# Transposed first products in tokenizer, FFN and mixture, gating and routed sums on DVE, and across-heads outputs placed by products

**Profiler page.** How to read it: one execution, slowest core, us unless ns; L and a number is a source line. 1 busy time by engine, 2 the same in 40 slices (tenths; PEclk the granted TensorE clock), 3 DMA queues, 4 the chain that set the end, 5 groups by cost and what they waited for, 6 DMA issues and landing times.

```text
span 150.4 us, 2130 instructions; the slowest of 8 cores (146.7 to 150.4 us)
## 1 busy us (share of the span) xinstructions
PE 133.7 (89%) x778; PEld 80.1 (53%) x778; DVE 72.4 (48%) x201; ACT 48.3 (32%) x126; POOL 32.9 (22%) x48
## 2 busy tenths in 40 slices
PE   5598897999899999896599897989999999999990
PEld 4254563537634665585378664434564665564350
DVE  0001653500574104598712667864467939945603
ACT  3001441351473341211220226245431831631320
POOL 8210200100100001346300391060014303501701
PEclk9999999999999999999956999999999999999998
DMA  4999999999999999999984000010001001000000
GB/s 110 194 310 344 335 337 316 348 341 333 339 291 307 341 330 352 341 326 352 292 191 109 21 0 0 14 40 10 0 0 53 11 2 49 10 4 0 0 0 20
DMA packets 7243, 25.47 MB, mean 169 GB/s; under 512 B 1317, under 2 KB 2425, under 8 KB 5881
## 3 DMA queue, kind: packets, MB, share of 16 engines
q1 hardware_dynamic: 6800, 25.11, 52.7%
q10 hardware_dynamic: 434, 0.24, 0.9%
HBM read 24.61 MB, written 0.07 MB: 164 GB/s over the span
## 4 chain that ended last, share of the span: by engine, by line
PE 61%; DVE 18%; issue 8%; DMA 4%; POOL 4%; ACT 3%; POOLq 0%; SPq 0%; DVEq 0%; ACTq 0%
PE f_bank L509 7%; PE a_bank L509 6%; PE a_bank L674 5%; PE f_bank L860 5%; DMA w<-in_weights 4%; PE f_bank L877 4%; PE a_bank L548 2%; POOL rstd L438 2%; PE a_bank L630 2%; PE f_bank L526 2%; PE a_bank L526 2%; DVE stats L1218 2%; PE s_bank L522 2%; PE s_bank L844 2%; PE a_bank L825 2%
## 5 line engine op out<-in xcount | busy, mean ns | idle before, releaser
L438 POOL TENSOR_TENSOR rstd<-var_eps,minus_half 72x1 f32<-72x1 f32 x14 | 8.1, 583 | 99.3 <-DVE var_eps L1220 93.1
L877 PE MATMUL f_bank<-w,hid 128*72 128x256 f32 x64 | 15.5, 382 | 0.0
L1218 DVE BATCH_NORM_STATS2 stats<-a_bank 72x6 f32<-72x256 f32 x4 | 1.7, 428 | 24.2 <-PE a_bank L674 8.4
L509 PE MATMUL a_bank<-w,xt 128*72 128x256 f32 (+1 forms) x40 | 12.8, 444 | 0.5 <-ACT xt L1026 0.5
L860 PE MATMUL f_bank<-w,x 128*72 128x512 f32 x24 | 11.0, 597 | 0.2 <-ACT x L1135 0.2
L509 PE MATMUL f_bank<-w,xt 128*72 128x512 f32 (+1 forms) x28 | 10.2, 505 | 0.9 <-DVE xt L1237 0.6
L877 PEld LDWEIGHTS f_bank<-w,hid 128*72 128x72 f32 x64 | 8.6, 143 | 3.8
L674 PE MATMUL a_bank<-w,scratch 128*72 128x256 f32 x36 | 8.3, 380 | 0.1
L509 PEld LDWEIGHTS a_bank<-w,xt 128*72 128x72 f32 x40 | 5.8, 153 | 4.4 <-issue 2.8
L993 ACT ACTIVATE z<-centred,rstd 72x128 f32<-72x128 f32 x5 | 2.0, 402 | 18.3 <-POOL rstd L438 18.3
L548 PE MATMUL a_bank<-w,scratch 128*72 128x256 f32 x12 | 5.6, 640 | 2.5 <-DMA w<-in_weights 2.5
(11 more groups left out here) (264 smaller groups left out, 260.3 us busy)
## 6 DMA issues: line engine op xcount, KB each, us to landing
w<-in_weights SPq DMA_DIRECT2D x10, 1024.0 KB, 25.2
w<-in_weights SPq DMA_DIRECT2D x6, 768.0 KB, 20.3
w<-in_weights SPq DMA_DIRECT2D x8, 512.0 KB, 17.0
w<-in_weights SPq DMA_DIRECT2D x12, 256.0 KB, 16.8
w<-in_residuals SPq DMA_DIRECT2D x1, 1440.0 KB
w<-w SPq DMA_DIRECT2D x18, 36.0 KB
kc<-in_constants SPq DMA_DIRECT2D x1, 279.0 KB, 6.8
scratch<-in_patches ACTq DMA_DIRECT2D x3, 72.0 KB, 5.8
```

The source lines that it names most:

```text
L438: nc.gpsimd.tensor_tensor(rstd[:, n:n + 1], var_eps[:, n:n + 1], minus_half[:], ALU.pow).then_inc(rstd_ready, 1)
L509: last = nc.tensor.matmul(o, lhs[:, k], weight(name, k, n, cols), start=start and k == 0, stop=stop and k == kn - 1)
L877: product = nc.tensor.matmul(o, hid[:, k], weight(f"e{e}_down", k, D, slice(0, D)), start=k == 0 and not last, stop=k == FB - 1)
L1218: step(v.bn_stats(stats[:], src))
```

**Starting point.**

| what | before |
|---|---|
| measured time | 153.09 us (152.76 to 153.42) |
| profiled execution, its own time | 152.75 us |
| span of its slowest core | 150.4 us |
| spans of the eight cores | 146.7 to 150.4 us |
| TensorE busy | 133.7 us (89%) |
| DVE, ACT, POOL busy | 72.4, 48.3, 32.9 us |
| share of the ending chain: PE, DVE, issue | 61%, 18%, 8% |
| HBM read | 24.61 MB |
| tokenizer's sum taken by DVE | at 14.85 us |
| first FFN's last product done | at 37.7 us |
| mixture's last product done | at 57.8 us |
| exponential of the across-heads softmax done | at 69.0 us |
| across-heads attention's sum done | at 81.7 us |
| span ends | at 150.4 us |

**Reference program.**

```python
h = silu(patches @ W1 + b1) @ W2 + b2                 # tokenizer, 768 -> 256 -> 256
h = h + linear_attention_block(layernorm(h))          # with an exact-gelu FFN, 256 -> 1024 -> 256
x = layernorm(h)                                      # mixture
shared = sum over 2 experts:  gelu(x @ up_s) @ down_s           # 256 -> 128 -> 256
gate   = softmax(x @ router) kept for its top 4 of 16
h = h + shared + sum over 16: (gelu(x @ up_r) * gate_r) @ down_r
x = layernorm(h)                                      # attention across the 16 heads of one token
Q, K, V = x @ Wq + bq, x @ Wk + bk, x @ Wv + bv       # each [token, 16 heads, 16]
out = softmax(Q K^T / 4) V                            # [token, head, 16], mixed into rows of 256
h = h + out @ Wo + bo
h = h + four gated encoder layers (layernorm(h))      # attention and 1024-wide FFN each, top 2 per image
```

**Change tried.**

- **Tokenizer.** The first weight comes in two parts instead of three and is the stationary operand, so that the product has features on partitions; bias and SiLU follow from PSUM. Only the identity part of the constants is loaded early; biases go through ACT's queue.
- **First FFN.** The same form in eight blocks of 128 features, with three blocks ahead of the second product; the bias is ACT's.
- **Mixture.** The same form for each of 18 experts, six ahead. The 2 shared experts sum in `total`; each routed one gets its own half bank, and DVE multiplies it by its gate and adds it to `h` in SBUF.
- **Across heads.** The queries of the replicated rest are projected a quarter each; DVE and POOL take four of eight products each, for keys and for values. The result is multiplied with a 0/1 group mask, and small products with loaded 0/1 matrices (`mix_at`) place it in `xt`'s layout in one bank, followed by one copy.
- **Order of loads.** `res_rows` is sent ahead of the fourth expert's weights, and both wait for the mixture; POOL adds `bias1` and `bias2` earlier.
- `stay_warm` counts change.

Long removed stretches are cut here; the functions above have them.

```diff
-WARM = {"load": 4, "norm0": 1, "norm1": 4, "norm2": 6, "heads": 8, "rest": 5, "pieces": 1, "rows": 2, "back": 2,
+WARM = {"load": 12, "half": 0, "norm0": 1, "y": 4, "norm1": 8, "norm2": 6, "heads": 12, "rest": 8, "back": 2,
...
+def mix_places():
+    first = np.zeros((P, 2, HALVES, IMG, 2, SPAN), np.float32)
+    for p in range(P):
+b, i, s = p // FIRST, p % FIRST // TOK, p % FIRST % TOK
+for odd in range(2):
+    first[p, odd, (odd + s // GROUP) % HALVES, i, b, (s + GROUP * odd) // (2 * GROUP)] = 1
+    rest = np.zeros((P, HALVES, IMG, 2 * TOK), np.float32)
+    for p in range(P):
+at = TOK * (p // REST) + FIRST - TOK + p % REST
+rest[p, at // GROUP % HALVES, IMG - 1, at // (2 * GROUP)] = 1
+    return np.concatenate([first.reshape(P, -1), rest.reshape(P, -1)], axis=1)
...
+    sp.dma_start(kc[:, K_IDENT:K_BLOCK], constants[:, K_IDENT:K_BLOCK]).then_inc(ident_dma, 16)
+    for _ in range(2):
+        load(next(names))
+    sp.dma_start(kc[:, K_BLOCK:], constants[:, K_BLOCK:]).then_inc(shape_dma, 16)
     for dst, src in ((rt, router), (gt, gate), (be2_rows, be2)):
         sp.dma_start(dst[:], src).then_inc(gates_dma, 16)
     for name in names:
         if name == f"e{EXPERTS - 1}_qkv":
-            sp.wait_ge(sum_full, 3)
+            sp.wait_ge(sum_full, 4)
+            sp.dma_start(res_rows.rearrange("p a b c -> p (a b c)"),
+                         residuals.rearrange("a b c -> (a b c)").partition_broadcast(T)).then_inc(residual_dma, 16)
         load(name)
-    sp.wait_ge(sum_full, 4)
-    sp.dma_start(res_rows.rearrange("p a b c -> p (a b c)"),
-                 residuals.rearrange("a b c -> (a b c)").partition_broadcast(T)).then_inc(residual_dma, 16)
...
+    cube = [P, HALF - SUMMED, HEADS, HD]
     pool.wait_ge(q_copied, 1)
     pool.wait_ge(first_copied, 1)
-    nc.gpsimd.tensor_tensor(heads_prod[:, a], q_sb[:, a].unsqueeze(2).to_broadcast(cube),
+    nc.gpsimd.tensor_tensor(heads_prod[:, on_pool], q_sb[:, on_pool].unsqueeze(2).to_broadcast(cube),
                             k_sb.unsqueeze(1).to_broadcast(cube), ALU.mult).then_inc(pool_products, 1)
     pool.wait_ge(first_copied, 2)
     pool.wait_ge(heads_exp, 1)
-    for a in (slice(VALUE_SHARE, PART), slice(PART, HALF)):
-        cube = [P, a.stop - a.start, HD, HEADS]
-        nc.gpsimd.tensor_tensor(heads_prod[:, a], hs[:, a].unsqueeze(2).to_broadcast(cube),
-                                v_sb.unsqueeze(1).to_broadcast(cube), ALU.mult).then_inc(pool_products, 1)
+    nc.gpsimd.tensor_tensor(heads_prod[:, on_pool], hs[:, on_pool].unsqueeze(2).to_broadcast(cube),
+                            v_sb.unsqueeze(1).to_broadcast(cube), ALU.mult).then_inc(pool_products, 1)
+    pool.wait_ge(residual_dma, 16)
+    nc.gpsimd.tensor_tensor(bias1, bias1, bias2, ALU.add).then_inc(bias1_ready, 1)
...
-    stay_warm(a_bank[1], "load")
-    for k in range(KP):
...
+    stay_warm(f_bank[0], "load")
+    tok_bank = [a_bank[1], a_bank[0]]
+    pe.wait_ge(patch_dma, 16)
+    for part in range(W1_PARTS):
+        wait_weight(f"tok_w1{part}")
+        for c in range(C):
+            for k in range(KW * part, KW * (part + 1)):
+                last = nc.tensor.matmul(tok_bank[c][:, 0:T], w[:, D * k + P * c:D * k + P * (c + 1)], xp[:, k],
+                                        start=k == 0, stop=k == KP - 1)
+            if part == W1_PARTS - 1:
+                last.then_inc(tok_full, 1)
+        if part < W1_PARTS - 1:
+            stay_warm(f_bank[0], "half")
     pe.wait_ge(row_dma, 16)
     pe.wait_ge(first_row_set, 1)
     add_bias(total, "tok_b2")
-    pe.wait_ge(ident_dma, 16)
-    pe.wait_ge(tok_copied, 1)
-    transpose_tokens(a_bank[1], z).then_inc(tok_t_full, 1)
...
-    def ffn_up(b, k):
-        last = nc.tensor.matmul(up_bank[b][0:T, :], xt[:, k], weight("l0_up", k, FF, slice(BANK * b, BANK * (b + 1))),
...
+    def ffn_up(j):
+        if j >= len(ffn_bank):
+            pe.wait_ge(hid_ready, j - len(ffn_bank) + 1)
+        for k in range(C):
+            last = nc.tensor.matmul(ffn_bank[j % len(ffn_bank)][:, 0:T],
+                                    weight("l0_up", k, FF, slice(P * j, P * (j + 1))), xt[:, k],
+                                    start=k == 0, stop=k == C - 1)
+        last.then_inc(up_full, 1)
+    def ffn_down(j):
+        pe.wait_ge(hid_ready, j + 1)
+        return nc.tensor.matmul(total, hid[:, j], weight("l0_down", j, D, slice(0, D)),
+                                start=False, stop=j == FB - 1)
+    lead = 3
+    for j in range(lead):
+        ffn_up(j)
     add_residual(total, h[:])
     wait_weight("l0_down")
-    ffn_down(0, 2)
-    ffn_transpose(1)
-    ffn_down(2, FB).then_inc(sum_full, 1)
+    for j in range(FB):
+        if j + lead < FB:
+            ffn_up(j + lead)
+        last = ffn_down(j)
+    last.then_inc(sum_full, 1)
...
-    moe_bank = [f_bank[0], f_bank[1], f_bank[2], a_bank[4], a_bank[0]]
-    for g, (_, n) in enumerate(UP_GROUPS):
+    def moe_up(e):
+        g, j = divmod(e, PER_BANK)
+        _, n = UP_GROUPS[g]
         wait_weight(f"moe_up{g}")
-        project(moe_bank[g][0:T, 0:n * P], xt, f"moe_up{g}", n * P, slice(0, n * P)).then_inc(moe_up_full, 1)
-    moe_t_bank = [a_bank[1], a_bank[3], f_bank[0], f_bank[1], f_bank[2]]
...
+        if e % 2 == 0 and e >= 6:
+            pe.wait_ge(moe_gelu, e // 2 - 2)
+        for k in range(C):
+            last = nc.tensor.matmul(f_bank[e // 2 % 3][:, T * (e % 2):T * (e % 2 + 1)],
+                                    weight(f"moe_up{g}", k, n * P, slice(P * j, P * (j + 1))), xt[:, k],
+                                    start=k == 0, stop=k == C - 1)
+        if e % 2:
+            last.then_inc(moe_up_full, 1)
+    def moe_down(e):
+        g, j = divmod(e, PER_BANK)
+        r = e - SHARED
         wait_weight(f"moe_down{g}")
-        pe.wait_ge(moe_t_ready, g + 1)
-        for j in range(n):
...
+        pe.wait_ge(moe_gelu, e // 2 + 1)
+        if r in (6, ROUTED - 2):
+            pe.wait_ge(router_exp, 1)
+        if 8 <= r < ROUTED - 2 and r % 2 == 0:
+            pe.wait_ge(routed_summed, r - 6)
+        if r == ROUTED - 2:
+            pe.wait_ge(routed_summed, 8)
+        product = nc.tensor.matmul(total if r < 0 else routed_place(r), act_t[:, e],
+                                   weight(f"moe_down{g}", j, D, slice(0, D)),
+                                   start=r >= 0, stop=r >= 0 or e == SHARED - 1)
+        if e == SHARED - 1:
+            product.then_inc(shared_full, 1)
+        elif r == ROUTED - 1:
+            product.then_inc(sum_full, 1)
+        elif r >= 0 and (r % 2 or r == ROUTED - 2):
+            product.then_inc(routed_full, 1)
+    ahead = 6
+    for e in range(ahead):
+        moe_up(e)
+    for e in range(MOE):
+        if e + ahead < MOE:
+            moe_up(e + ahead)
+        moe_down(e)
...
-    qk_rest, v_rest = s_bank[:, 1], f_bank[0][:, 0:D]
-    add_bias(qk_rest, "l1_qkv_b", slice(0, 2 * D))
+    k_rest, q_rest_bank, v_rest = s_bank[:, 1, 0:D], f_bank[0][:, 0:D // 4], f_bank[0][:, 0:D]
+    quarters = [(slice(P // 4 * n, P // 4 * (n + 1)), slice(D // 4 * n, D // 4 * (n + 1))) for n in range(4)]
+    add_bias(k_rest, "l1_qkv_b", slice(D, 2 * D))
     norm_transposed()
     wait_weight("l1_qkv")
     t.more(norm_t_ready, C)
...
         last = project(q_first[r], x_first[:, :, r], "l1_qkv", 3 * D, f, start=False)
     last.then_inc(heads_full, 1)
+    pe.wait_ge(residual_ready, 4)
+    for r, f in quarters:
+        nc.tensor.matmul(q_rest_bank[r], first_row[:, r], row[:, rowat["l1_qkv_b"]][:, f], start=True, stop=False)
     pe.wait_ge(rest_ready, C)
-    project(qk_rest, x_rest, "l1_qkv", 3 * D, slice(0, 2 * D), start=False).then_inc(heads_full, 1)
+    for k in range(C):
+        for r, f in quarters:
+            nc.tensor.matmul(q_rest_bank[r], x_rest[:, k, r], weight("l1_qkv", k, 3 * D, f),
+                             start=False, stop=k == C - 1)
+    project(k_rest, x_rest, "l1_qkv", 3 * D, slice(D, 2 * D), start=False).then_inc(heads_full, 1)
...
-    stay_warm(a_bank[3], "heads")
-    pieces = heads_t.rearrange("p (h r j) -> p h r j", h=PARTS, j=PIECES)
...
     pe.wait_ge(rest_out, 1)
-    nc.tensor.transpose(f_bank[0][0:HD, 0:P], heads_o[:, HALF], ident(slice(0, P), P)).then_inc(heads_t_full, 1)
-    stay_warm(a_bank[4], "rest")
...
+    for f in range(HALVES):
+        nc.tensor.matmul(mixed[P // 2 * f:P // 2 * (f + 1)], omask_rest.rearrange("p g d -> p (g d)"), at_rest[:, f],
+                         start=True, stop=False)
+    stay_warm(f_bank[1], "rest")
+    pe.wait_ge(heads_out, 1)
+    for n in range(SUMMED):
+        mix(n)
+    pe.wait_ge(heads_out, 2)
+    for n in range(SUMMED, HALF):
+        last = mix(n)
+    last.then_inc(mix_full, 1)
+    stay_warm(f_bank[1], "back")
     wait_weight("l1_out")
-    pe.wait_ge(mix_ready, PARTS)
+    pe.wait_ge(mix_ready, 1)
     project(total, xt, "l1_out", D, slice(0, D), start=False).then_inc(sum_full, 1)
...
+    for j in range(FB):
```

(179 more changed lines are left out.)

143 lines of the change are left out of this document (26 added, 117 removed).

**Outcome.** The edit cost 4.8% of the run time.

The changed kernel takes 160.08 us (159.19 to 160.98); the kernel before, timed beside it, takes 153.05 us. The ratio is 1.048, with a 95% interval of 1.043 to 1.053: slower by about 7 us. Medians and ranges here are over all executions, some of which run in a slower state; ratios are of the others alone, so kernels are compared by ratios. The profiled execution took 159.0 us, the span of its slowest core 156.8 us (150.4 us before).

A forecast was written before the change was run, and what follows sets the result against it. TensorE was taken to bound most of the kernel, with DVE, copies and a low clock setting the pace behind the across-heads softmax. Terms of minus 3, 1, 2 and 3.5 summed to minus 9.5 us: 143.5 us, range 139.5 to 148.

The forecast's parts named there:

- The residual rows: Load of the residual rows: TensorE waits on the weight stream only in the tokenizer, so moving them should be worth nothing.
- Tokenizer, forecast minus 3: Tokenizer: copy and transposes dropped, last part's columns halved; the sum of 14.8 us ready near 11.8, minus 3 us.
- First FFN, forecast minus 1: First FFN: eight transposes and two copies go, sixteen short matmuls replace 3.4 us of wide products; minus 1 us.
- the estimate of 0.19: First FFN and mixture: one warm matmul with 128-wide weights and 72 moving columns was estimated at 0.19 us.
- Mixture, forecast minus 2: Mixture: upward products from 7.8 to 6.8 us, 18 transposes (about 1.2) go, last DVE addition adds about 0.45; minus 2.
- Heads, forecast minus 3.5: Across-heads softmax, exponential to projection: old path 11 us, new about 7.5, with TensorE still cold; minus 3.5 us.
- the placing products: Across heads, within the new path of about 7.5 us: the products that place the result, claimed at 0.7 us.
- The way to end slower that was named: Mixture and FFN: 128-wide weight loading at twice the estimate loses 10 us; with colder clock 156 us; slower's chance 0.03.

**Why the prediction was wrong.**

The prediction was 143.5 us, 9.5 us faster, with 0.91 on faster by over 2%; measured were 160.08 us against 153.05. The main cause of the measured outcome is the order of work on POOL: the changed kernel puts the wait for the residual rows and the addition of two bias rows ahead of the root of the fifth norm, and the rest of the kernel waits for that root. With POOL's old order put back alone the ratio to the kernel before goes from 1.048 to 0.986; with POOL's new order alone in the old kernel it goes from 1 to 1.077.

- **The residual rows: this step failed.** The prediction said that moving them is worth nothing, because TensorE waits for weights only in the tokenizer. It looked at TensorE's waits and at the load, and not at what stands behind the load's wait on POOL. The rows landed at 84.3 us on the slowest core of the changed kernel, 30 us after they were sent; the variance of the fifth norm was ready at 77.9, and the root ran at 86.6, after 2.3 us of addition. By the medians over the cores the stop costs 5.1 us between the fourth and fifth norm (25.35 against 20.26 with POOL's old order). The Trainium skill (TensorE: Matmul & The Clock Gate, Architectural detail: the array is 16× 32×32, not 1× 128×128) calls GpSimd's queue strict FIFO; this trace agrees, with a root whose variance was ready for 8.8 us while POOL stood at a wait and did an addition that have nothing to do with it.
- **The clock behind that stop: not priced.** TensorE was idle for 8.8 us, and from 86 to 95 us it ran at a mean granted clock of 0.60, against 1.00 behind the fifth norm before. From the fifth norm to the end the cores took 70.66 us (median) where the kernel before took 67.90, although only the place of POOL's one addition changed in this part of the code; with POOL's old order it was 68.23.
- **Sent early did not mean landed early.** In the queue of the weights the rows took 26 us in the median over the cores (30 on the slowest), and 16.6 us when they were sent from ACT's queue instead. The move ahead of the fourth expert's weights brought them in at 77.7 to 84.3 us on the eight cores, against 84.3 to 87.4 before, and on seven of the eight that was still behind the variance of the fifth norm.
- **Tokenizer, forecast minus 3: the products, yes; the gain, no.** The sum is there 1.4 us earlier by the medians (11.54 against 12.98), 4.3 us on the slowest core. That varies from one execution to the next: in the three other kernels with this tokenizer the median was 13.1, 11.4 and 12.2 us, and in the old kernel with POOL's new order 13.2, so 3 us is not shown. The last part of the weight was not halved either: it streams 432 columns in six products instead of 512 in two. Those six took 1.56 us, where the last four had taken 3.66. The prediction put these four at the low clock; each took 0.92 us, twice the 0.43 of later ones, but the trace grants 1.00 there, so what slowed them stays open. The gain was then lost behind the sum. Most constants now load behind two more weights, and POOL waits for them ahead of the first norm's roots. On the slowest core they landed at 12.6 us where the variance was ready at 11.4, TensorE was idle for 2.25 us, the granted clock was 0.60 from 15 to 19 us, and the first attention products took 3.38 us instead of 1.92 (below, the changed kernel's POOL and TensorE, then TensorE before). At the second norm the changed kernel is 1.0 us behind. With POOL's old order and these roots ahead of that wait the ratio to the kernel before is 0.975, with POOL's old order alone 0.986.

```profile
12.59 0.56 POOL L463 COPY scratch<-kc 72x8 f32<-72x8 f32 x4 [8.61 <-DMA kc<-in_constants]
13.19 1.07 POOL L448 TENSOR_TENSOR rstd<-var_eps,minus_half 72x1 f32<-72x1 f32 x2
15.21 3.38 PE L516 MATMUL f_bank<-w,xt 128*72 128x256 f32 x8 [0.61 <-DVE xt L1217]
...
17.99 1.92 PE L509 MATMUL f_bank<-w,xt 128*72 128x256 f32 x8 [0.61 <-DVE xt L1237]
```

- **First FFN, forecast minus 1:** it was minus 0.65 us (norm 2 to 3: 10.27 against 10.92). Two products of a 128x128 weight with 72 columns took 0.40 us in the chain, 0.20 each, as the estimate of 0.19 had it.
- **Mixture, forecast minus 2: this step failed too.** TensorE's part did shrink, from 20.1 to 18.5 us. (The forecast's own terms, 1.0 for the products, 1.2 for the transposes, less 0.45, come to 1.75.) But the tail, from the last product to the finished sum, is 2.0 us, not 0.45. DVE adds a routed product every 0.58 us and TensorE delivers the last ones every 0.43 us, so the sum is ready 2.0 us after the last product:

```profile
53.97 1.06 DVE L1307 SCALAR_TENSOR_TENSOR h<-a_bank,gates,h 72x256 f32<-72x256 f32 x2
...
55.13 0.48 DVE L1307 SCALAR_TENSOR_TENSOR h<-s_bank,gates,h 72x256 f32<-72x256 f32 x1
55.72 0.48 DVE L1307 SCALAR_TENSOR_TENSOR h<-f_bank,gates,h 72x256 f32<-72x256 f32 x1
56.23 0.42 DVE L1198 BATCH_NORM_STATS2 stats<-h 72x6 f32<-72x256 f32 x1
```

  (This is DVE's timeline of the changed kernel; the last product ended at 54.2 us.) Norm 3 to 4 takes 20.48 us against 20.11, and behind that wait TensorE's clock is low again on six of the eight cores: the first key projection took 1.94 us on the slowest core, not 1.10. That was read from the trace; no run took the mixture out alone.
- **Heads, forecast minus 3.5: right.** From norm 4 to norm 5 the kernel with POOL's old order takes 20.26 us against 23.59, so minus 3.3. From the exponential of the across-heads softmax to the output projection it takes 7.6 us on every core, the 7.5 of the forecast, where the kernel before took 9.6 to 10.9. Of the terms inside, the placing products took 1.36 us and not 0.7, in part beside DVE's last steps.
- **The way to end slower that was named**, products bound by loading 128-wide weights, was not it: 0.20 us per product. Its price was off as well: the 52 short products at twice 0.19 us cost 9.9 us more, which turns the gain of 3 into a loss of 7, not of 10.

The terms that hold (0.65 for the FFN, 3.3 for the heads), less what is lost up to the second norm (1.0 us in the changed kernel, 1.8 with POOL's old order), in the mixture (0.4) and behind the fifth norm (0.3), come to 1.5 to 2.3 us. The changed kernel with POOL's old order has a ratio of 0.986 (0.975 to 0.997), about 2 us.

**What to carry to other kernels.**

Before moving a wait or an instruction on an in-order engine, list what stands behind it in that engine's program and when each of those becomes ready; a wait for a transfer goes behind everything that does not need the transfer. A transfer's landing is read from the trace, not from when it is issued: behind a full queue it was 23 to 30 us here. Where a sum moves from TensorE to another engine, compare the two engines' pace over the last items, since the lag and not one addition is what the next stage sees.

**What the runs showed of the hardware that was not expected.**

- A long POOL operation held up some of DVE's operations, whatever their size, and not others. Beside the 2.35 us addition a 128x256 product on DVE took 1.80 us (0.43 without it), and a 72x4 comparison took 2.27 us (0.23 without it) in the kernel with POOL's old order and the first roots ahead of the constants, on its slowest core (DVE's timeline):

```profile
87.77 0.44 DVE L1225 TENSOR_SCALAR pick<-lg,top 72x4 f32<-72x4 f32 x1
88.24 2.27 DVE L1226 TENSOR_SCALAR pick<-lg,top 72x4 f32<-72x4 f32 x1
90.54 0.15 DVE L1227 TENSOR_REDUCE lim<-pick 72x1 f32<-72x4 f32 x1
```

  POOL's addition ran from 88.14 to 90.48 us there. The Trainium skill (SBUF — State Buffer, SBUF: two separate sides) describes an exclusive lock on a port pair that both engines share, held for a whole instruction; of DVE's operations it names those with two inputs in SBUF and those in certain fast modes. The traces agree: each time the held operation of DVE ended within 0.3 us of POOL's, while DVE's product of 128x1024 elements with one input in PSUM took 1.21 us beside a POOL product of 2.35 us on every core, and its sum of 1024 elements 1.22 us, as without POOL.
- TensorE's granted clock was 0.60 in the mean from 86 to 95 us, behind an idle time of 8.8 us (78.8 to 87.6), and an idle time of 2.25 us in the first norm was already followed by products at the lower of the two clocks (3.38 us for what took 1.92).
- The same 1.44 MB transfer took 26 us (median over the cores; 23 to 30) in a queue behind weights and 16.6 us (16 to 19) from another queue beside them.
